# A reordered beginning, the bias product moved into unit 0, feed-forward mixes in halves, and the last row sums on TensorE

**Profiler page.** How to read it: one execution, slowest core, us unless ns; L and a number is a source line. 1 busy time by engine, 2 the same in 40 slices (tenths; PEclk the granted TensorE clock), 3 DMA queues, 4 the chain that set the end, 5 groups by cost and what they waited for, 6 DMA issues and landing times. The chain is left out here.

```text
span 402.5 us, 6011 instructions; the slowest of 8 cores (392.7 to 402.5 us)
## 1 busy us (share of the span) xinstructions
PE 357.5 (89%) x1702; PEld 240.6 (60%) x1702; DVE 237.7 (59%) x525; ACT 165.5 (41%) x335; POOL 267.3 (66%) x359
## 2 busy tenths in 40 slices
PE   6869889789999899989997999999986999799864
PEld 2647657455666656666665566666653756567342
DVE  3844592369666746695768457856684476834222
ACT  2332334334355245443552354425435363454511
POOL 7537346947878587858783678687888187755650
PEclk9977989989999899999998999999999899999885
DMA  6856309602930690049104910391259000000011
GB/s 179 221 138 145 89 2 202 139 2 66 222 80 0 137 205 1 2 104 213 50 3 93 218 31 0 83 204 30 70 122 203 2 0 2 1 0 2 0 52 52
DMA packets 18671, 33.89 MB, mean 84 GB/s; under 512 B 4048, under 2 KB 11216, under 8 KB 18640
## 3 DMA queue, kind: packets, MB, share of 16 engines
q1 hardware_dynamic: 18128, 33.06, 36.0%
q10 hardware_dynamic: 512, 0.46, 0.6%
HBM read 7.22 MB, written 1.05 MB: 21 GB/s over the span
## 5 line engine op out<-in xcount | busy, mean ns | idle before, releaser
L1042 POOL TENSOR_TENSOR acc_sb<-acc_sb,p_sb 128x512 f32<-128x512 f32 (+3 forms) x160 | 153.0, 991 | 23.0 <-PE y_ps L624 17.7
L773 ACT ACTIVATE p_sb<-st_ps 128x512 f32<-128x512 f32 (+3 forms) x160 | 72.2, 468 | 108.1 <-PE st_ps L611 102.3
L610 PE MATMUL st_ps<-q,k 128*128 128x512 f32 (+1 forms) x192 | 74.7, 390 | 5.7 <-ACT p_sb L773 4.3
L590 PE MATMUL g_ps<-k,q 128*128 128x384 f32 (+3 forms) x192 | 66.0, 385 | 14.4 <-DVE far_max L919 6.1
L919 DVE CUSTOM_DVE_ANT_0 masked<-g_ps,mask_b 128x256 bf16<-128x256 f32 (+3 forms) x128 | 61.8, 500 | 28.2 <-PE g_ps L590 28.0
L1029 POOL TENSOR_SCALAR_AFFINE_SELECT p_sb<-p_sb 128x128 f32<-128x128 f32 x112 | 36.2, 344 | 50.6 <-ACT p_sb L773 50.1
L611 PE MATMUL st_ps<-q,k 65*128 65x512 f32 (+1 forms) x192 | 67.2, 351 | 0.0
L590 PEld LDWEIGHTS g_ps<-k,q 128*128 128x128 f32 (+1 forms) x192 | 35.2, 191 | 41.3 <-issue 14.6
L624 PE MATMUL y_ps<-p_sb,v 128*64 128x512 f32 (+3 forms) x320 | 58.0, 478 | 0.9 <-POOL p_sb L1029 0.9
L923 DVE TENSOR_REDUCE far_low<-g_ps 128x1 f32<-128x384 f32 (+1 forms) x64 | 41.6, 650 | 18.5 <-PE g_ps L590 18.4
L610 PEld LDWEIGHTS st_ps<-q,k 128*128 128x128 f32 x192 | 36.5, 190 | 22.1 <-ACT p_sb L773 9.0
(11 more groups left out here) (101 smaller groups left out, 527.8 us busy)
## 6 DMA issues: line engine op xcount, KB each, us to landing
k<-parts SPq DMA_DIRECT2D x84, 128.0 KB, 4.1
q<-parts SPq DMA_DIRECT2D x28, 256.0 KB, 4.1
q<-parts SPq DMA_DIRECT2D x34, 128.0 KB, 3.8
w_raw<-wqk SPq DMA_DIRECT2D x7, 256.0 KB, 4.5
k<-parts SPq DMA_DIRECT2D x22, 64.0 KB, 2.0
out_acc<-x SPq DMA_DIRECT2D x4, 256.0 KB, 6.2
wv_raw<-wv SPq DMA_DIRECT2D x4, 256.0 KB, 5.5
wo_sb<-wo SPq DMA_DIRECT2D x1, 1024.0 KB, 7.2
```

Of the source, the lines that this page charges most:

```text
L590: done(e, mm(g[:, 0:width], q_sb[s][0:rows, 0, h, P * t:P * t + P], k1[s][0:rows, h, lo:lo + width], start=True, stop=True))
L610: mm(st, k1[s][:, h, P * j:P * j + P], q_sb[s][:, 0, h, q], start=True, stop=False)
L773: A(probs(e.n), st_ps[e.n % 2][:, c0:HALF], ACT.Exp, scale=SCALE).then_inc(S["exp_done"], 1)
L1042: tt(a, a, probs(e.n), ALU.add).then_inc(S["acc_done"], 1)
```

**Timings so far.**

| what | before |
| --- | --- |
| time, median of 3 runs (lowest, highest) | 405.35 us (404.21, 406.98) |
| time of the profiled execution | 404.57 us |
| span of the slowest core, core 7 | 402.5 us |
| PE busy | 357.5 us (89%) |
| PE weight load busy | 240.6 us (60%) |
| DVE busy | 237.7 us (59%) |
| ACT busy | 165.5 us (41%) |
| POOL busy | 267.3 us (66%) |
| PE busy, 20 to 25, 25 to 30 us | 2.80, 3.49 us of 5 (clock 1.00, 0.51) |
| PE busy, 45 to 50 us | 3.63 us of 5 |
| PE and DVE busy, 50 to 60 us | 8.51 and 10.00 us of 10 |
| PE busy, 385 to 390, 390 to 395 us | 2.79, 1.98 us of 5 (clock 1.00, 0.54) |
| PE busy, 395 to 403 us | 3.75 us of 8 (clock 0.50) |

**Computes.**

```python
xn = _layernorm(x, axis=-1)
x = x + _L0_attn_ref(xn, W_in, b_in, W_out, b_out) + _L0_ffn_ref(xn, W_r, W_k, W_v, mu_r, mu_k)
...
    proj = x @ W_in.T + b_in              # q, k, v of 16 heads
    q = _rope(q, sin, cos)
    k = _rope(k, sin, cos)
    att = einsum('bhqd,bhkd->bhqk', q, k) * scale
    att = softmax(where(tril, att, -inf))
    y = einsum('bhqk,bhkd->bhqd', att, v)
    return y @ W_out.T + b_out
...
    x_prev = concatenate([zeros, x[:, :-1, :]], axis=1)
    xr = mu_r * x + (1.0 - mu_r) * x_prev
    xk = mu_k * x + (1.0 - mu_k) * x_prev
    r = sigmoid(xr @ W_r.T)
    return r * (square(relu(xk @ W_k.T)) @ W_v.T)
```

**Patch.**

1. Beginning: the split of unit 1's weights stands earlier. The layout of unit 0's far half for the first head goes out on ScalarE's queue, in two groups of transfers (the rounded parts, then the remainders), and for the second head on SyncE's queue; they signal apart. In unit 0 VectorE adds and GpSimd subtracts in the rotation, and SyncE places the rows of maxima. The far maxima, projections and values change their order.
2. The spread of the value bias becomes one instruction, and it and the bias product move from the beginning into steps 2 and 3 of unit 0.
3. Feed-forward: the mix of a quarter is made in two halves at different places; the chain's steps are placed anew.
4. Ending: the last three steps' probabilities are no longer added up by GpSimd. TensorE sums the accumulated part and these six blocks in PSUM. The reciprocal and the scaling go in two pieces of 256 rows.
5. A store waits for its own feed-forward quarter rather than for all four.

```diff
@@ -32,6 +32,8 @@
 STEPS = len(TILES) // 2
 LAST_STEP = (3, 11)
+LAST_ADDED = 8
+
 def first_column(n):
     half, j, _ = TILES[n]
...
@@ -196,18 +198,20 @@
                 at[s + 1, "a"] += [("mt", dict(far=0, u=nxt))]
             done += count
     if u == 0:
+        at[2, "c"] += [("spread", {})]
+        at[3, "c"] += [("bo", {})]
         at[4, "c"] += [("xb", {})]
     if u == NP - 3:
         at[11, "c"] += [("ffw", {})]
     if u == NP - 2:
         for f, s in enumerate((0, 4, 8, 11)):
             at[s, "a"] += ffn(f, "xsum")
-    for f, first in enumerate((2, 7, 12, 16)):
-        for kind, behind, place in (("ffs", 0, "a"), ("ffs", 0, "b"), ("ffx", 1, "b"), ("ffk", 2, "b"), ("ffr", 2, "c"),
-                                    ("ffe", 3, "c"), ("ffd", 4, "b"), ("ffg", 5, "a"), ("ffv", 5, "c")):
+    for f, first in enumerate((1, 7, 13, 17)):
+        for kind, part, behind, place in (("ffs", 1, 0, "a"), ("ffs", 0, 0, "b"), ("ffx", 1, 1, "a"), ("ffx", 0, 1, "c"), ("ffk", 0, 2, "b"),
+                                          ("ffr", 0, 3, "a"), ("ffe", 0, 4, "a"), ("ffd", 0, 4, "c"), ("ffg", 0, 5, "b"), ("ffv", 0, 6, "a")):
             s = first + behind - STEPS * (u - NP + 2)
             if 0 <= s < STEPS:
-                at[s, place] += [(kind, dict(f=f, part=int(kind == "ffs" and place == "b")))]
+                at[s, place] += [(kind, dict(f=f, part=part))]
     if u == NP - 1:
         at[10, "c"] += out_project(0, u) + out_project(1, u) + [("store", dict(k=k)) for k in range(2)]
     ev = []
...
@@ -224,20 +228,21 @@
     ev += [("stats", dict(q=0)), ("stats", dict(q=1)), ("ln", dict(half=0))]
     ev += [("stats", dict(q=2)), ("stats", dict(q=3)), ("whi", dict(u=0)), ("wlo", dict(u=0)), ("warm", dict(k=18))]
     ev += [("xt", dict(half=0, c=c)) for c in range(CK)]
-    ev += [("ln", dict(half=1)), ("wvhi", dict(u=0)), ("wvlo", dict(u=0)), ("warm", dict(k=4))]
+    ev += [("ln", dict(half=1)), ("wvhi", dict(u=0)), ("wvlo", dict(u=0)), ("whi", dict(u=1)), ("wlo", dict(u=1)), ("warm", dict(k=4))]
     ev += project(0, 0, 0) + project(0, 1, 0) + turn(0, 0)
     ev += [("xt", dict(half=1, c=c)) for c in range(CK)]
     ev += values(0, 0) + hi(0, 0) + [("near_operands", {})] + values(1, 0) + lo(0, 0)
-    ev += [("near_rest", {}), ("whi", dict(u=1)), ("wlo", dict(u=1)), ("wload", dict(u=2)), ("wvload", dict(u=2))]
-    ev += project(1, 0, 0) + project(1, 1, 0) + turn(1, 0) + project(0, 0, 1) + project(0, 1, 1) + hi(1, 0) + turn(0, 1) + lo(1, 0)
-    ev += [("far_operands", {})] + maxima(0, 0, 8) + values(2, 0) + [("mt", dict(far=0, u=0))] + values(3, 0)
-    ev += project(1, 0, 1) + project(1, 1, 1) + turn(1, 1) + [("spread", {}), ("bo", {})]
+    ev += [("near_rest", {}), ("wload", dict(u=2)), ("wvload", dict(u=2))]
+    ev += project(1, 0, 0) + project(1, 1, 0) + turn(1, 0) + project(0, 0, 1) + project(0, 1, 1)
+    ev += turn(0, 1)[:1] + hi(1, 0) + turn(0, 1)[1:] + [("far_rounded", {})]
+    ev += maxima(0, 0, 4) + lo(1, 0) + maxima(0, 4, 4) + project(1, 0, 1) + [("mt", dict(far=0, u=0))] + [("far_rest", {}), ("far_operands", {})]
+    ev += project(1, 1, 1) + turn(1, 1) + values(2, 0) + values(3, 0)
     return ev
 def ending():
     u = NP - 1
-    return visit(u, 9, 10, 11) + acc(u, 9, 10, 11) + row_sums(1, u) + \
+    return visit(u, 9, 10, 11) + [("last_sum", {})] + [("last_norm", dict(q=q)) for q in range(2)] + \
         [e for k in (2, 3) for e in out_project(k, u) + [("store", dict(k=k))]]
...
@@ -490,19 +500,24 @@
                 dma(q_sb[0][at, :, h, 0:HALF].bitcast(F32), q_part).then_inc(S["near_hi"], 16)
                 dma(k1[0][at, h, 0:HALF].bitcast(F32), parts[k_rows, part, 0:HALF].bitcast(F32)).then_inc(S["near_hi"], 16)
-        def lay_out_first(dma, s, h, cols, laid_out, rounded=True):
+        def lay_out_first(dma, s, h, cols, laid_out, parts_of=range(4)):
             q_rows, k_rows = (slice(base + 32 * h, base + 32 * h + 32) for base in (0, KD))
             width = cols.stop - cols.start
-            for part in range(4):
+            for part in parts_of:
                 at = slice(32 * part, 32 * part + 32)
                 if part >= 2:
                     dma(q_sb[s][at, 0, h, cols].bitcast(F32), parts[q_rows, part, cols].bitcast(F32)).then_inc(laid_out, 16)
-                elif rounded:
+                else:
                     q_part = parts[q_rows, part, cols].bitcast(F32).rearrange("p (o t) -> p o t", o=1).broadcast_to([32, 2, width])
                     dma(q_sb[s][at, :, h, cols].bitcast(F32), q_part).then_inc(laid_out, 16)
-                if part >= 2 or rounded:
-                    dma(k1[s][at, h, cols].bitcast(F32), parts[k_rows, part % 2, cols].bitcast(F32)).then_inc(laid_out, 16)
+                dma(k1[s][at, h, cols].bitcast(F32), parts[k_rows, part % 2, cols].bitcast(F32)).then_inc(laid_out, 16)
+
+        def place_row(dma, e):
+            for h in range(2):
+                row = q_sb[e.u % 2][KD:KD + 1, 1, h, HALF * e.far:HALF * e.far + HALF]
+                dma(row.bitcast(F32).rearrange("o (t q) -> o t q", t=4), mrow[e.far][4 * h:4 * h + 4, :].bitcast(F32))\
+                    .then_inc(S["row_far" if e.far else "row_near"], 16)
         def lay_out_second(dma, s, h, cols, laid_out):
             k_rows = slice(KD + 32 * h, KD + 32 * h + 32)
...
@@ -631,9 +648,26 @@
                     ins = mm(g[KD * h:KD * h + KD, :], ones[:, 0:KD], acc_sb[:, e.half, h, :], start=True, stop=True)
                 done(e, ins)
+            def do_last_sum(e):
+
+                u, g = NP - 1, job(e)
+                done_by = [n for n in range(len(TILES)) if TILES[n][0] == 1 and n // 2 <= LAST_ADDED]
+                pe.wait_ge(S["acc_done"], added_through(u, done_by[-1]))
+                for h in range(2):
+                    narrow(g, h, acc_sb[:, 1, h, :], 0, start=True)
+                for n in range(done_by[-1] + 1, len(TILES)):
+                    ins = narrow(g, TILES[n][2], probs(n), first_column(n), stop=n >= len(TILES) - 2)
+                done(e, ins)
+
+            def narrow(g, h, terms, c0, start=False, stop=False):
+                return mm(g[KD * h:KD * h + KD, c0:HALF], ones[:, 0:KD], terms, start=start, stop=stop)
+
             def do_oproj(e):
                 g = job(e)
-                pe.wait_ge(S["y_ready"], 2 * e.u + 1 + e.k // 2)
+                if (e.u, e.k // 2) == (NP - 1, 1):
+                    pe.wait_ge(S["piece_ready"], e.k - 1)
+                else:
+                    pe.wait_ge(S["y_ready"], 2 * e.u + 1 + e.k // 2)
                 for k in range(2):
                     t = 2 * e.k + k
                     ins = mm(g[:, D * k:D * k + D], y_sb[:, P * t:P * t + P], wo_sb[:, e.u, :], start=True, stop=True)
...
@@ -643,7 +677,7 @@
                 g = job(e)
                 if e.f == 0:
                     pe.wait_ge(S["ff_weights"], 48)
-                pe.wait_ge(S["ff_mixed"], e.f + 1)
+                pe.wait_ge(S["ff_mixed"], 2 * e.f + 1)
                 for o in range(CK):
                     for c in range(CK):
                         ins = mm(g[:, FQ * o:FQ * o + FQ], wk_sb[:, c, P * o:P * o + P], mixed[:, 1, c, :], start=c == 0, stop=c == CK - 1)
...
@@ -665,7 +700,7 @@
                 done(e, ins)
             run(pe, dict(warm=do_warm, bo=do_bo, xt=do_xt, proj=do_proj, vproj=do_vproj, max=do_max, mt=do_mt, qk=do_qk, pv=do_pv,
-                         sum=do_sum, oproj=do_oproj, ffk=do_ffk, ffr=do_ffr, ffv=do_ffv))
+                         sum=do_sum, last_sum=do_last_sum, oproj=do_oproj, ffk=do_ffk, ffr=do_ffr, ffv=do_ffv))
         @block.scalar
         def _(act):
...
@@ -720,7 +760,8 @@
                         eng.wait_ge(S["near_hi"], 16 * 8)
                         eng.wait_ge(S["near_rest"], 16 * 12)
                     else:
-                        eng.wait_ge(S["far_in"], 16 * 20)
+                        eng.wait_ge(S["far_first"], 16 * 10)
+                        eng.wait_ge(S["far_second"], 16 * 10)
                 elif e.u > 1:
                     eng.wait_ge(S["operands_first"], 16 * Q_DMAS * (e.u - 1))
                     eng.wait_ge(S["operands_second"], 16 * Q_DMAS * (e.u - 1))
...
@@ -729,6 +770,20 @@
             def do_near_operands(e):
                 act.wait_ge(S["hi_ready"], 1)
                 lay_out_near(act.dma_start, 1)
+
+            def do_far_rounded(e):
+                act.wait_ge(S["hi_ready"], 2)
+                lay_out_first(act.dma_start, 0, 0, slice(HALF, T), S["far_first"], range(2))
+                for part in range(2):
+                    at, k_rows = slice(KD + 32 * part, KD + 32 * part + 32), slice(KD, KD + 32)
+                    act.dma_start(k1[0][at, 0, HALF:T].bitcast(F32), parts[k_rows, part, HALF:T].bitcast(F32)).then_inc(S["far_first"], 16)
+
+            def do_far_rest(e):
+                act.wait_ge(S["lo_ready"], 2)
+                for part in (2, 3):
+                    at = slice(32 * part, 32 * part + 32)
```

(103 more changed lines are left out.)

2 lines of the change are left out of this document (1 added, 1 removed).

**Predicted.** TensorE was taken to bound the middle, with the change acting at the two ends where it waits. 405.35 less 2.5 us (beginning) and 4.5 us (ending), feed-forward 0, gave 398.3, rounded to 398.5 us; range 394.5 to 403 us.

**Outcome.** The edit saved 4.1% of the run time.

The kernel after the change took 388.8 us by the ratio to the kernel before, 0.9591 with a 95% interval of 0.9508 to 0.9675: 16.6 us less than 405.35 us. In two of its four executions (418.86 and 397.55 us) one die ran at a lower clock than the other, so the comparison rests on the other two, 387.24 and 389.88 us; the plain median of all four is 393.72 us.

What follows compares the result with a forecast made beforehand.

Steps and rivals of the forecast that it cites:

- the beginning's net 2.5 us: Before unit 0: up to 8.8 us gained, less 3.7 us for the moved product and 2.6 us lost to VectorE.
- the ending's 4.5 us: End of the kernel: 3.0 us from sums on TensorE, 0.6 us from quarter pieces, 0.9 us from the clock.
- the feed-forward's 0: Feed-forward halves: they only move work between steps that TensorE fills anyway, so 0 us gained.
- The bias product inside unit 0: Unit 0: TensorE must still do the moved product inside a busy unit, so 3.7 us of the gain goes back.
- The gain ahead of unit 0: Before unit 0's far part: weights' wait 3.7, bias product 3.7 and far layout's wait 1.4, up to 8.8 us saved.
- The loss inside unit 0 to row maxima: Unit 0: VectorE is full with row maxima, so some 2.6 us are lost.
- The sums: Ending: narrow sums on TensorE take 2.5 us at full clock instead of 3.47 + 1.98 us, saving 3.0 us.
- The pieces: Ending: quarter pieces let the last product start 0.6 us sooner.
- half of the product's 3.75 us to 1.89 us: Last product: a shorter wait may keep the clock up; half the difference counted, 0.9 us.
- The other side: Bias product and feed-forward open waits, ScalarE's transfers delay exponentials: 410 us; slower by over 1% given 0.05.

**Why the prediction was wrong.**

I forecast 398.5 us, 7 us less, and the kernel takes 388.8 us. The sign was right and the mechanisms at both ends were seen, but three parts of the sum were too small (the beginning's net 2.5 us, the ending's 4.5 us, the feed-forward's 0), and the range (394.5 to 403) did not hold the time.

**The main cause of the measured gain.** Both ends of the kernel are chains in which TensorE waited (3.71 us for weights at the beginning, 3.47 us for GpSimd's additions at the end), and much of what followed the waits ran at half the clock. The change takes these two waits out, and more of what follows runs at the full clock: unit 0's near sums came 6.0 us earlier, the ending took 6.0 us less, and the feed-forward's stretch 2.1 us less. By single parts run alone against the kernel before, the ending alone took 0.979 of its time, the beginning alone 0.982 and the feed-forward alone 0.990; multiplied they make 0.952, within the interval of the whole (0.951 to 0.968).

**The bias product inside unit 0: forecast 3.7 us back, measured nothing.** This is the largest miss. I charged the moved product in full, because I took unit 0 for a unit that TensorE fills. It is not. From SyncE's first transfer of unit 1's layout to its end there are 17.2 us in the kernels with the product in that stretch and in those without it (17.16 to 17.24 us between the medians of eight cores). With the product moved back to the beginning, the near sums of unit 0 came 5.05 us later than in the kernel after (88.36 against 83.31 us), and the whole took 5.5 us more by the medians of a few runs (ratios to the kernel before of 0.973, 0.964 to 0.982, against 0.959, 0.951 to 0.968). The profile before had the sign of it: the core's DMA engines were busy with that layout from 62 to 77 us, their share at 0.82 to 1.14 in each slice of 1 us, at 190 to 291 GB/s. In the timeline of the kernel before VectorE stands idle for 7.69 us during the layout, ScalarE's rounding waits for its end, and TensorE waits 3.77 us behind it:

```profile
72.11 0.29 DVE L919 CUSTOM_DVE_ANT_0 masked<-g_ps,mask_b 128x128 bf16<-128x128 f32 x1 [7.69 <-PE g_ps L590]
...
77.16 1.06 ACT L715 ACTIVATE parts<-rope 128x1024 fp32r<-128x1024 f32 x1 [3.99 <-DMA k<-parts]
...
81.71 0.44 PE L590 MATMUL g_ps<-k,q 128*128 128x384 f32 x1 [3.77 <-DVE near_max L919]
```

TensorE's busy time from 50 to 60 us, 8.51 us of 10, did not show who sets the pace afterwards.

**The gain ahead of unit 0: forecast up to 8.8 us, measured 6.0 us.** The first exponential moved from 45.13 to 39.10 us. The waits of 3.71 us for the weights and the 3.69 us of the product were each worth about 5 us when put back alone (4.95 and 5.2 us). Together that is more than the 6.0 us gained: if the two prices added up, the first exponential of the kernel after without both would come at 49.3 us, later than the 45.13 us before. Either they don't add up or other parts of the new order cost something; no run has both turned back, and this stays open. Of the two queues the traces show that the wait for the far layout fell from 1.37 us only to 0.56 us, and that the first score waits 1.01 us for the row of maxima. They were not run alone, and their own share stays open.

**The loss inside unit 0 to row maxima: forecast 2.6 us, measured 1.9 to 2.8 us** from the first exponential to the start of unit 1's layout: 2.8 us between the medians of the two marks (13.96 to 16.76 us), 1.9 us by the cores' own stretches (13.74 to 15.61 us). The 2.6 us had no working behind them, so their nearness is luck in part. The cause is not shown to be VectorE alone, since the order of values and projections changed, too.

**Behind the layout: forecast nothing, measured 2.7 us back** (12.98 to 10.28 us, from ScalarE's rounding to unit 0's near sums). Two things differ there. One is the clock: the four cores of the kernel after with none of the low clock in this stage took 10.2 to 10.4 us, the two with 6.8 us of it 12.0 and 12.2 us, and every core before had 3.4 or 6.8 us of it. The other is a meeting of VectorE and GpSimd, told below. It is in all eight cores of the kernel before and in none of the kernel after. At the same 6.8 us of low clock, the core before on which VectorE's instruction took 1.58 us needed 11.95 us for the stage, and the two on which it took 3.20 and 3.36 us needed 13.57 and 13.73 us.

**The ending: forecast 4.5 us, measured 6.0 us.** The sums were to save 3.0 us and saved 3.3 us (from the last values' end to the sums' end 5.45 us before, 2.16 us after, on the slowest core of each). The pieces were to save 0.6 us and saved 0.7 us (2.16 to 1.48 us). The term mis-sized was the clock: I counted half of the product's 3.75 us to 1.89 us, 0.9 us, and it fell to 1.97 us in full, 1.8 us. Before, it took 3.75 us on all eight cores. With the idle stretch ahead of the sums filled with matmuls whose result nobody reads, and all waits kept, it took 1.96 to 1.97 us at the same place on five of eight cores and 3.6 us on the others. So the low clock was in the main a consequence of the idle stretch. What remains of the 6.0 us, 0.2 to 0.3 us, is within the cores' spread.

**The feed-forward: forecast 0, measured 2.1 us between the two traces.** I took it for work moved between steps that TensorE fills. One of the four mixes stood on the path: VectorE's 3.40 us ahead of the join of the far maxima, with TensorE waiting 2.57 us. With the feed-forward moved alone, the stretch took 45.5 us instead of 47.6 us. The wait itself is worth 0.9 us of it (46.44 us on the core before that had none of the low clock); where 3.4 us of low clock stood in the stretch, it cost 1.7 us more. The chain that ended last in the kernel before names that mix with a piece of 2.95 us.

**The other side.** The route to 410 us (new waits in full units, ScalarE's exponentials held up by its transfers) did not come. ScalarE's new transfers fall between 26.9 and 35.0 us of the kernel after, before its first exponential at 39.17 us.

**What to carry to other kernels.**

Before charging moved work in full to its new place, find out who sets the pace there. A stretch between two fixed events that keeps its length in kernels with and without the work (here 17.2 us of layout by DMA) takes it in for nothing, as long as the stretches around it don't grow. Price a wait of TensorE as the wait plus what follows it at the low clock; here a wait of 3.5 us was followed by a product at 3.75 instead of 1.97 us. And look for off-path work of an engine that stands ahead of a tiny instruction which everyone waits for, such as a join of maxima, and split the large one or place it behind.

**What the runs showed of the hardware that I had not expected.**

An instruction of VectorE with two operands in SBUF took longer beside GpSimd's additions, by nearly the whole time in which they met. Kernel before, core 7, and then kernel after, core 2, from the timelines:

```profile
74.97 4.99 POOL L1042 TENSOR_TENSOR acc_sb<-acc_sb,p_sb 128x512 f32<-128x512 f32 x4
...
78.26 2.78 DVE L887 TENSOR_TENSOR parts<-rope,parts 128x1024 fp32r<-128x1024 f32 x1 [2.37 <-ACT parts L715]
```

```profile
68.41 5.00 POOL L1109 TENSOR_TENSOR acc_sb<-acc_sb,p_sb 128x512 f32<-128x512 f32 x4 [1.00 <-PE y_ps L641]
...
74.50 1.23 DVE L948 TENSOR_TENSOR parts<-rope,parts 128x1024 fp32r<-128x1024 f32 x1 [4.19 <-ACT parts L755]
```

GpSimd's four additions end at 79.96 us before, 1.70 us after VectorE has begun, and VectorE's instruction takes 2.78 us instead of 1.23 us. After, they end 1.1 us ahead of it. At this place the instruction took 1.58 to 4.22 us on the cores before, met by GpSimd for 0.50 to 3.20 us, and 1.23 us on every core after, where the two don't meet. It goes with the beginning and not with chance: in all four kernels with the beginning of before the two met on every core (1.58 to 4.22 us), and in the four with the new beginning, the product moved back or the weights split late included, on none (1.22 to 1.23 us). Which part of the new order brings GpSimd's additions forward is not shown. The page "SBUF — State Buffer" of the Trainium skill (section "Who interferes with whom") states that a VectorE instruction with two SBUF inputs contends with a GpSimd instruction that reads SBUF; the two rows agree.

The middle of the kernel, which the change does not touch, varies by itself. From unit 1's to unit 6's near sums the cores of one execution differ by 8 us (197.2 to 205.6 us before), with 0 us at the low clock on the fastest and 3.4 to 13.7 us on the others; the slowest had 10.2 us, so the low clock is not all of it. A single profile of a kernel like this is therefore to be read stage by stage, by the median of the cores, before the slowest span is believed.
